# Folding the value weights in two steps over both row halves, with new queue priorities and other dummy products

### What does this kernel compute?

```python
x = x + 0.5 * L0_ffn(layernorm(x))      # token-shift FFN, 128 x 128 weights
x = x + L0_attn(layernorm(x))
x = x + 0.5 * L0_ffn(layernorm(x))
x = x + 0.5 * L1_ffn(layernorm(x))      # ternary weights
x = x + L1_attn(layernorm(x))
x = x + 0.5 * L1_ffn(layernorm(x))

def L1_attn(x):                         # B, 256, 128; H, D = 16, 64
    qkv = x @ W_qkv + b_qkv
    q, k, v = ...                       # [B, 256, 16, 64] each
    k = k + pos_enc
    attn = softmax(einsum('bqhd,bkhd->bhqk', q, k) / sqrt(64))
    out = einsum('bhqk,bkhd->bqhd', attn, v).reshape(b, s, H * D)
    return out @ W_out + b_out
```

### Which lines change?

The folding ran in four groups of four products, one row half and one group of heads at a time, all in bank 3, each group waiting until the one before it had been read from the bank. Now it runs in two steps of eight products, which alternate between the row halves, one half writing bank 3 and the other bank 2. The two banks are read by ScalarE and VectorE as before. The first maxima wait for the folding to be done with bank 2. The planner gets other numbers for leads, slack, the slack of planning again, and stages, so that the order on all queues is planned anew. The 25 dummy transposes ahead of the last turn are replaced by 16 dummy products of three kinds: six fp32r ones over 64 rows with 256 columns, four fp32 ones into 64 output rows with 256 columns, and six fp32 ones over 64 rows with 128 columns, alternating between halves.

```diff
-LEAD, SLACK = (0.55, 0.12, 0.0, 0.36, 1.89, 1.25, 0.78, 0.39, 0.71, 2.01, 0.57), 0.283
+LEAD, SLACK = (0.51, 0.12, 0.36, 0, 2.27, 1.68, 0.51, 0, 0.93, 2.46, 0), 0.318
-PLANS, REPLAN_SLACK = 4, 0.287
+PLANS, REPLAN_SLACK = 4, 0.291
-STAGES = (0.05, 0.37, 0.94, 1.25, -0.12, 1.06, 3.25, 0.63, 0.96, 2.78, 2.72, 1.66, 2.42, 4.88, 5.0, 5.32, 5.5, 5.0, 6.0, 5.92, 5.84, 6.4, 6.71)
+STAGES = (0.57, 0.84, 0.93, 1.24, -0.03, 0.45, 2.81, 0.67, 1.13, 1.53, 3.07, 1.36, 2.44, 4.52, 5.32, 4.99, 6.01, 5.41, 5.94, 6.29, 5.66, 6.38, 6.76)
...
-        VO_BANK, HALF_PAIRS = 3, PAIRS // 2
+        VO_BANKS, HALF_PAIRS = (3, 2), PAIRS // 2
+        VO_BANK = VO_BANKS[0]
...
-        def vo_pe(i):
+        def vo_pe(half):
 
             def run(pe):
-                half, par = divmod(i, 2)
-                r = slice(par * D, (par + 1) * D)
                 pe.wait_ge(u["attn1_b_loaded"], 16 * 4)
                 pe.wait_ge(u["vo_T"], 2)
-                if i:
-                    pe.wait_ge(u["vo_lo"], i)
+                if half:
+                    pe.wait_ge(u["vo_lo"], 2 * half)
                 for k in range(HALF_PAIRS):
-                    mm = pe.matmul(banks[VO_BANK][:, k * P:(k + 1) * P], wvT[r, half * HALF_PAIRS + k, :],
-                                   wout[r, half * HALF_PAIRS + k, :], start=True, stop=True)
-                mm.then_inc(u["vo_ready"], 1)
+                    for par in range(2):
+                        r = slice(par * D, (par + 1) * D)
+                        mm = pe.matmul(banks[VO_BANKS[par]][:, k * P:(k + 1) * P], wvT[r, half * HALF_PAIRS + k, :],
+                                       wout[r, half * HALF_PAIRS + k, :], start=True, stop=True)
+                        if k == HALF_PAIRS - 1:
+                            mm.then_inc(u["vo_ready"], 1)
             return run
...
-            (1 + i, *planned) for i in range(VO_GROUPS) for planned in (
-                ("pe", vo_pe(i), 1.2), ("act", vo_hi_act(i), 0.59), ("dve", vo_lo_dve(i), 0.72))])
+            (1 + half, *planned) for half in range(VO_STEPS) for planned in (
+                ("pe", vo_pe(half), 1.2), ("act", vo_hi_act(2 * half), 0.59), ("act", vo_hi_act(2 * half + 1), 0.59),
+                ("dve", vo_lo_dve(2 * half), 0.72), ("dve", vo_lo_dve(2 * half + 1), 0.72))])
...
                     eng.wait_ge(u["k_zeroed"], 4)
+                    eng.wait_ge(u["vo_lo"], VO_GROUPS)
...
+            def keep_warm_tiled(eng):
+
+                for _ in range(3):
+                    for par, r in enumerate(HALF):
+                        eng.matmul(banks[S_BANK[par]][:, 0:S], halves_of[r, 0, 0, 0:P], halves_of[r, 0, 1, :],
+                                   start=True, stop=True)
+                for _ in range(2):
+                    for par, r in enumerate(HALF):
+                        eng.matmul(banks[S_BANK[0]][r, 0:S], p1[:, 0, par, 0, 0:D], p1[:, 0, par, 1, :],
+                                   start=True, stop=True)
+                for _ in range(3):
+                    for par, r in enumerate(HALF):
+                        eng.matmul(banks[S_BANK[par]][:, 0:P], p1[r, 0, 0, 0, 0:P], p1[r, 0, 0, 1, 0:P],
+                                   start=True, stop=True)
...
-                        for _ in range(KEEP_WARM):
-                            eng.transpose(banks[S_BANK[0]][:, 0:P], ident[:, :], ident[:, :])
+                        keep_warm_tiled(eng)
```

More of the change, by code:

```diff
@@ L398, in run @@
                 act.wait_ge(u["vo_ready"], i + 1)
-                act.copy(wvo_hi[:, vo_heads(i), :], banks[VO_BANK][:, :].rearrange("p (h c) -> p h c", c=C)
+                act.copy(wvo_hi[:, vo_heads(i), :], banks[VO_BANKS[i % 2]][:, :].rearrange("p (h c) -> p h c", c=C)
                          ).then_inc(u["vo_hi"], 1)
@@ L405, in run @@
                 dve.wait_ge(u["vo_hi"], i + 1)
-                dve.tensor_tensor(wvo_lo[:, vo_heads(i), :], banks[VO_BANK][:, :].rearrange("p (h c) -> p h c", c=C),
+                dve.tensor_tensor(wvo_lo[:, vo_heads(i), :], banks[VO_BANKS[i % 2]][:, :].rearrange("p (h c) -> p h c", c=C),
                                   wvo_hi[:, vo_heads(i), :].bitcast(F32), ALU.subtract).then_inc(u["vo_lo"], 1)
             return run
-        VO_GROUPS = 4
+        VO_GROUPS, VO_STEPS = 4, 2
         def v_ones_pool(pool):
@@ L904, in misc_freed @@
             if before is None:
-                return layer_end(VO, VO_GROUPS) + HOPS["dve"]
+                return layer_end(VO, VO_STEPS) + HOPS["dve"]
             return misc_done("dve" if before[0] == "tern project" else "act", before)
@@ L978, in part_ready @@
                 free_at = done("dve", "even", n - 1) if n > APART_FROM else odd_done(n - 1)
-                return max(done("act", "exp 0", n), free_at, layer_end(VO, VO_GROUPS),
+                return max(done("act", "exp 0", n), free_at, layer_end(VO, VO_STEPS),
                            misc_done("act", ("values", J * (t.pr // PG) + J - 1, b)))
```

### Where does the old version spend its time?

How to read it: one execution, slowest core, us unless ns; L and a number is a source line. 1 busy time by engine, 2 the same in 40 slices (tenths; PEclk the granted TensorE clock), 3 DMA queues, 4 the chain that set the end, 5 groups by cost and what they waited for, 6 DMA issues and landing times.

```text
span 241.7 us, 6725 instructions; the slowest of 8 cores (238.5 to 241.7 us)
## 1 busy us (share of the span) xinstructions
PE 224.7 (93%) x1653; PEld 207.3 (86%) x1653; DVE 154.4 (64%) x478; ACT 148.9 (62%) x376; POOL 81.4 (34%) x136
## 2 busy tenths in 40 slices
PE   6779998999999999999989999999999999999892
PEld 5659976877889989999979999999999999999781
DVE  4555785667877677577784755687566666665541
ACT  4315675554657777777746767666776776766420
POOL 4552362123535234253342213315233223521212
PEclk9988999999999999999999999999999999999999
DMA  4793000000599586555975464683875668655000
GB/s 119 84 246 130 4 1 0 4 0 0 127 227 215 135 214 138 132 133 130 213 182 130 113 174 106 161 194 87 193 188 150 149 170 205 158 131 133 0 1 23
DMA packets 18573, 29.61 MB, mean 123 GB/s; under 512 B 2510, under 2 KB 14312, under 8 KB 18408
## 3 DMA queue, kind: packets, MB, share of 16 engines
q1 hardware_dynamic: 18388, 29.12, 50.5%
q10 hardware_dynamic: 148, 0.07, 0.1%
HBM read 3.49 MB, written 0.52 MB: 17 GB/s over the span
## 4 chain that ended last, share of the span: by engine, by line
PE 82%; issue 5%; ACT 4%; DMA 3%; DVE 3%; SPq 1%; POOL 1%; DVEq 0%; ACTq 0%; POOLq 0%
PE bank L1257 24%; PE bank L1211 7%; PE bank L1235 7%; PE bank L1236 6%; PE bank L1283 3%; PE bank L1284 3%; PE bank L1193 3%; PE bank L1285 3%; PE bank L1194 3%; PE bank L1195 3%; DMA w_raw<-in_L_ffn_W_v 2%; PE bank L520 2%; PE bank L614 2%; DMA qk_parts<-halves_of 2%; PE bank L478 2%
## 5 line engine op out<-in xcount | busy, mean ns | idle before, releaser
L1257 PE MATMUL bank<-v,w_raw 128*128 128x129 f32 x512 | 68.5, 278 | 1.8 <-ACT w_raw L1331 0.6
L1411 DVE TENSOR_REDUCE nm<-bank 128x2 fp32r<-128x512 f32 x64 | 44.1, 690 | 33.5 <-PE bank L1211 33.0
L1257 PEld LDWEIGHTS bank<-v,w_raw 128*128 128x128 f32 x512 | 62.1, 191 | 3.8 <-issue 3.1
L1331 ACT ACTIVATE w_raw<-bank 128x512 f32<-128x512 f32 x64 | 37.7, 596 | 9.6 <-PE bank L1236 9.6
L1461 POOL TENSOR_TENSOR odd_sum<-o_odd,odd_sum 128x256 f32<-128x256 f32 x24 | 17.4, 727 | 55.6 <-ACT o_odd L1351 55.6
L1443 POOL TENSOR_TENSOR halves_of<-k_sum,halves_of 128x256 fp32r<-128x256 f32 x32 | 23.5, 734 | 36.8 <-ACT halves_of L1370 36.5
L1235 PE MATMUL bank<-qk_parts 128*128 128x256 f32 x128 | 34.6, 294 | 0.8 <-ACT qk_parts L1359 0.8
L1236 PE MATMUL bank<-qk_parts 128*128 128x256 f32 x128 | 33.0, 281 | 0.0
L1359 ACT CAST qk_parts<-bank 1x256 fp32r<-1x256 f32 x64 | 23.2, 362 | 13.2 <-PE bank L1220 12.2
L1211 PE MATMUL bank<-qk_parts 128*128 128x256 f32 x128 | 27.7, 298 | 1.5 <-ACT qk_parts L1359 1.1
L1398 DVE SCALAR_TENSOR_TENSOR x<-bank,rden,x 128x128 f32<-128x128 f32 x72 | 22.0, 347 | 6.2 <-DVE rden L1392 6.0
(11 more groups left out here) (144 smaller groups left out, 425.8 us busy)
## 6 DMA issues: line engine op xcount, KB each, us to landing
qk_parts<-halves_of SPq DMA_DIRECT2D x64, 256.0 KB, 3.8
qk_parts<-halves_of SPq DMA_DIRECT2D x64, 128.0 KB, 2.5
w_raw<-in_L_attn_W_qkv SPq DMA_DIRECT2D x1, 1536.0 KB, 15.9
wout<-in_L_attn_W_out SPq DMA_DIRECT2D x1, 512.0 KB
out<-x SPq DMA_DIRECT2D x4, 128.0 KB, 3.3
x<-in_x SPq DMA_DIRECT2D x1, 384.0 KB, 5.5
w_raw<-in_L_attn_w_qkv SPq DMA_DIRECT2D x1, 192.0 KB, 4.3
x<-in_x SPq DMA_DIRECT2D x1, 128.0 KB, 2.2
```

What stands on the lines that cost most here:

```text
L1257: mm = eng.matmul(o_head(t, par)[:, j, :], p1[:, t.slot, par, c, j * P:(j + 1) * P], v1[:, c, 2 * t.pr + par, :], start=(c == 0), stop=(c ...
L1331: eng.activation(p1[:, t.slot, par, :, :], halves(S_BANK[par], S), ACT.Exp, scale=ATTN1_SCALE).then_inc(q["exp_ready"], 1)
L1411: eng.tensor_reduce(nm1[:, t.slot, :, M_ROW[par]], halves(MAX_BANK, S), AX_X, ALU.max, negate=True).then_inc(q["max_ready"], 1)
```

### How fast was the old version?

| what | before |
|---|---|
| median of 3 runs | 244.14 us (243.4 to 244.46) |
| profiled execution, slowest core's span | 241.7 us |
| spans of the 8 cores | 238.5 to 241.7 us |
| TensorE busy | 224.7 us (93%) |
| VectorE busy | 154.4 us (64%) |
| ScalarE busy | 148.9 us (62%) |
| GpSimd busy | 81.4 us (34%) |
| share of the chain of waits on TensorE | 82% |

### Faster or slower?

New time over old: 1.0049, so close to no change.

The change makes the kernel slightly slower. Over 20 runs each, the kernel after takes 244.69 us in the median (243.69 to 246.01), the kernel before 243.59 us (242.22 to 244.48). The ratio is 1.0049, 95% interval 1.0031 to 1.0067: 1.2 us more, with an interval of 0.8 to 1.6. The ratios further down are to the kernel before in the same session (medians 243.53 and 243.36 us); they leave out executions in a slower state, such as one of 258.8 us with the granted clock at 0.86 on two cores of one die, and are not exact quotients of the medians. The profiled execution of after has a span of 242.2 us on its slowest core.

The account below looks back on a forecast made before the run. TensorE was taken to bound the kernel, busy 39.12 of 40 us in the pair loop. From 244.1 us, 1.3 for the fold and 0.6 for the dummies were subtracted, the order counting 0: 242.2 us, range 240.3 to 244.7.

Parts of the forecast that it names:

- The new queue priorities: All queues: little to win inside the pair loop, a few idle microseconds ahead and around its entry; 0, spread 1.5 us.
- opposite row halves run side by side: Folding of value weights: if so, eight products take what four take now, 2 x 1.09 us less.
- Of the 2.2 us freed: Folding ahead of the pair loop: most of the gain reaches the loop's start, counted as 1.3 us.
- The new dummies take 2.0 us side by side: End of kernel, ahead of the turn of x: 4.0 us in a row, 2.0 in pairs; gains about 0.6 us.
- The strongest way to the other side: Halves don't overlap: fold gains nothing, dummies 1.1 us longer, order costs 0.7 us at loop entry; 246.0 us.

### Why was the prediction wrong?

The prediction was 242.2 us, with 0.60 for faster by over 0.5%; the kernel takes 244.69 us and is 0.49% slower, at the very end of the stated range (240.3 to 244.7) and on the other side of the kernel before. The main cause is the new order of the queues. With the new fold and the new dummies in the old order the kernel took 242.73 us (ratio to before 0.9959); the same in the new order takes 244.69 us (1.0049). The new order costs 2.2 us by these ratios, and 2.6 us by the segments from the first turn of the value weights on, of which 2.35 us are idle time of TensorE that the timelines list, 0.57 of it ahead of the pair loop's first maxima and 1.78 after.

The steps, one by one:

- The new queue priorities can't win much inside the loop, and the new order is priced at 0, with a spread of 1.5 us either way. This is the step that failed: the order cost 2.2 to 2.6 us, more than the spread, and 1.78 us of it inside the loop and at its entry. The bound was put on one side only: a TensorE that is busy for 39.12 of 40 us leaves little to win, but nothing in that figure limits what a worse order loses. How much an order can lose was shown by planning the new fold with the old numbers: 252.4 us, 9 us more than before; the stretch from the first maxima to the last turn of x is 9.6 us longer, and the one ahead of it gives 0.4 us back.
- If opposite row halves run side by side, eight products take what four took, 1.09 us. Right: both steps take 1.09 us. The Trainium skill, "TensorEngine Tiling (Array Packing)", section "Theoretical Speedup", states up to 2x where the small dimension is at most 64; by that rule, the trace agrees.
- Of the 2.2 us freed, 1.3 us reach the end. Mis-sized a little: with the fold alone and all queues as they were, the stretch up to the first maxima was 0.97 us shorter and the kernel took 242.37 us, ratio 0.9958, which is 1.0 us: of the 2.2 us, 1.2 were lost on the way and not 0.9. The old groups had stood in waits for VectorE and ScalarE; with two of them gone TensorE waits 0.39 and 0.22 us there.
- The new dummies take 2.0 us side by side and give 0.6 us. Mis-sized: they hold TensorE for 2.43 us in the trace, where the 25 old ones held it for 235.89 - 233.16 = 2.73 us, and the turn of x follows VectorE's last x after 0.59 us (0.80 us before), where 2.0 us would have left it almost no wait. With the dummies alone replaced, the time from the first maxima to the end was 0.12 us shorter, and the ratio was 0.9995 (0.9968 to 1.0022). In the trace the four 256-column ones into half the output rows hold TensorE for 1.01 us in place of the 0.86 us counted, the six of 128 columns for 0.87 in place of 0.8, and the six fp32r ones for 0.55 in place of 0.35.
- The strongest way to the other side had the row halves not overlapping. They do overlap; only its last part, a new order that costs time at the loop's entry, happened, and in more places than the entry.

Put together from these stretches, from the first turn of the value weights to the end: fold -0.99, dummies -0.15 on top of it, order +2.57, which is +1.43 us, against +1.2 us (0.8 to 1.6) by the runs. Fold and dummies together were counted at 1.9 us and gave 1.14; the order, counted at 0, is the larger miss and turned the sign.

### What carries over to other kernels?

When a change comes with a new static order of all queues, give the order a price of its own, with a longer tail on the slow side: on an engine that is nearly full, an order has little to win and can lose several times as much. Test the local gain with the order frozen, before the planner runs again on the changed parts; here the frozen order gave 0.4% where planning anew lost 0.5% or 3.8%. When reading an order, look at what TensorE has left to do between a product whose result another engine must copy and the next product that needs the copy; at the gap shown near the end of the loop the old order kept half a pair's weighing back and waited 0.40 us, the new one kept nothing and waited 1.04 us. That moving this filler alone would win the time back is read from the timelines, and no run tried it.

### What did the runs show of the hardware?

- Eight fp32 products (sixteen instructions) over 64 rows took 1.09 us when neighbours alternated between the row halves, and 1.64 us when four of one half were followed by four of the other. Four products of one half took 1.09 us in the old groups, so that eight would make 2.18 us. So some time is saved even with the halves apart; whether by the second bank or by the one change of half in mid-step wasn't tried.
- The gain per product is smaller for two other kinds of pairs: fp32r products over 64 rows with 256 columns came at 0.55 / 6 = 0.09 us each, where full ones follow each other in the loop at 0.12 us; fp32 products into 64 output rows with 256 columns came at 1.01 / 4 = 0.25 us each, where full ones take 0.43 us.
- Within one execution the eight cores differ almost only ahead of the first turn of the value weights: its start lies between 28.4 and 31.6 us in the kernel before, and the 204 us from there to the last turn of x agree within 0.2 us. (In the kernel of 252.4 us they didn't: from the first maxima on its cores spread over 1.9 us.) Part of the scatter goes with the granted clock. Between 10 and 20 us it was 1.00 on four cores, whose turns start at 28.4 to 29.1 us, and 0.67 to 0.84 on the other four (a mean over the stretch, so partly 2.4 and partly 1.2 GHz), whose turns start at 29.9 to 31.6 us. From 30 us on it was 0.99 or 1.00 on every core of before and after. Effects of 0.1 to 1 us, which the runs' intervals don't resolve, are read from such segments.
